# Where VectorE runs the three convolution taps of a channel chunk: spread over a scan step, or in one row behind its scan

## The edit

In half steps 1, 3, 5 and 7 VectorE's order was: tap 0, drive of the next half step, tap 1, scan, tap 2. It is now: drive, scan, tap 0, tap 1, tap 2. The taps themselves, their operands and their semaphores are as they were. The order within the prologue stays.

```diff
             def prepare(u, step):
+                for m in range(EC):
+                    if step == F_X[m] + 1:
+                        for k in range(TAPS - 1):
+                            convolve(u, m, k)
                 if u[1] % 2 == 0:
...
-            def taps(u, step, k):
-                for m in range(EC):
-                    if step == F_X[m] + 1:
-                        convolve(u, m, k)
-
             def unit(u, before=True, own=True, nxt=True):
                 for step in range(SS if own else T_GATE + 1):
...
-                    if nxt:
-                        taps(u, step, 0)
                     at_u, s = at(u, step + 1)
                     if s % 2 == 0 and (own if at_u == u else nxt):
                         drive(at_u, s)
-                    if nxt:
-                        taps(u, step, 1)
                     if own:
                         scan(u, step)
                     if nxt:
-                        taps(u, step, 2)
                         prepare(u, step)
...
             for step in range(SS):
-                for k in range(TAPS - 1):
-                    taps(PROLOGUE, step, k)
                 prepare(PROLOGUE, step)
```

## The program it belongs to

```python
xz = jnp.einsum('bld,ed->ble', h, inproj)
xc, z = jnp.split(xz, 2, axis=-1)
xc = jax.nn.silu(causal_conv(xc, convw, convb))     # 4 taps along l, for each of 512 channels
xdbl = jnp.einsum('ble,fe->blf', xc, xproj)         # split into dt, B, C
...
def step(h, inp):                                   # 16 states for each channel
    h = dA * h + (dt_t * x_t)[..., None] * B_t[:, None, :]
    y = jnp.einsum('ben,bn->be', h, C_t)
...
y = (y + xc * Dp) * jax.nn.silu(z)
return jnp.einsum('ble,de->bld', y, outproj)
```

## The kernel as it stood

| what | value |
|---|---|
| time, median of 3 runs | 4315.09 us (4314.34 to 4323.29) |
| the profiled execution's own time | 4321.6 us |
| its span | 4319.7 us |
| VectorE busy | 3258.1 us (75%) |
| GpSimd busy | 3286.2 us (76%) |
| ScalarE busy | 2393.8 us (55%) |
| TensorE busy, matmuls | 3103.6 us (72%) |
| scan, L869, x1024 | 1693 ns each |
| drive on VectorE, L852, x512 | 910 ns each |
| tap, L814, x384 | 592 ns each |
| weighing on GpSimd, L993, x1024 | 1827 ns each, 606.4 us idle before it, nearly all for VectorE's scan |
| drive on GpSimd, L983, x512 | 1681 ns each, 54.8 us idle before it |

### Profiler output for the unedited kernel

One profiled execution on the slowest core, in us unless ns is written; L12 is line 12 of the kernel. 1 busy time (PEld: TensorE's weight loads), 2 busy tenths in 40 slices (PEclk: granted clock), 3 DMA queues, 4 the chain that ended last, 5 costly groups with the idle time before them and its releaser, 6 DMA issues. The chain is left out here.

```text
span 4319.7 us, 51719 instructions
## 1 busy us (share of the span) xinstructions
PE 3103.6 (72%) x10332; PEld 1841.0 (43%) x10332; DVE 3258.1 (75%) x4225; ACT 2393.8 (55%) x4671; POOL 3286.2 (76%) x2057
## 2 busy tenths in 40 slices
PE   2677777777777777777777777777777774445987
PEld 1344434443444344444444444444444442334775
DVE  1578787878787878787878787878787885886566
ACT  0566565656565656565655655656565662113765
POOL 3488788878887888788878888888888895664376
PEclk8788989889988998899889988998889897556999
DMA  1233334343333343333333433333333333624898
GB/s 55 93 133 116 133 113 140 113 137 115 132 118 135 113 134 119 132 113 133 119 133 113 139 113 132 120 133 113 133 119 133 114 132 113 234 92 141 256 325 292
DMA packets 234154, 591.77 MB, mean 137 GB/s; under 512 B 21569, under 2 KB 147282, under 8 KB 233682
## 3 DMA queue, kind: packets, MB, share of 16 engines
q1 hardware_dynamic: 215890, 540.58, 36.2%
q0 software_dynamic: 18048, 49.31, 3.5%
HBM read 518.45 MB, written 104.77 MB: 144 GB/s over the span
## 5 line engine op out<-in xcount | busy, mean ns | idle before, releaser
L993 POOL TENSOR_TENSOR pr<-hs,grp 128x742 f32<-128x742 f32 x1024 | 1860.1, 1827 | 606.4 <-DVE hs L869 605.1
L471 PE MATMUL y_ps<-pr,ident 128*128 128x371 f32 x4096 | 1657.2, 539 | 478.1 <-POOL pr L993 345.9
L869 DVE TENSOR_TENSOR_SCAN hs<-da,dbx 128x744 f32<-128x744 f32 x1024 | 1715.4, 1693 | 206.2 <-ACT da L631 104.1
L631 ACT ACTIVATE da<-dt,neg_a 128x370 f32<-128x370 f32 x2048 | 1084.2, 562 | 858.6 <-DVE hs L869 849.8
L471 PEld LDWEIGHTS y_ps<-pr,ident 128*128 128x128 f32 x4096 | 825.1, 212 | 1169.5 <-POOL pr L993 592.8
L983 POOL TENSOR_TENSOR dbx<-dtx,grp 128x742 f32<-128x742 f32 x512 | 860.5, 1681 | 54.8 <-DVE dtx L841 54.8
L442 PE MATMUL misc<-u_t,w_in 128*128 128x371 f32 x1024 | 443.8, 562 | 251.8 <-DVE xc L814 150.8
L852 DVE TENSOR_TENSOR dbx<-dtx,b_ps 128x742 f32<-128x742 f32 x512 | 465.7, 910 | 44.3 <-ACT b_ps L641 44.3
L814 DVE SCALAR_TENSOR_TENSOR xc<-misc,vec,xc 128x368 f32<-128x368 f32 (+2 forms) x384 | 227.3, 592 | 334.3 <-ACT xc L556 334.0
L641 ACT ACTIVATE b_ps<-grp 128x371 f32<-128x371 f32 x512 | 243.4, 475 | 333.1 <-DVE dbx L852 294.8
L442 PEld LDWEIGHTS misc<-u_t,w_in 128*128 128x128 f32 x1024 | 213.1, 220 | 468.4 <-DVE xc L814 192.0
(11 more groups left out here) (147 smaller groups left out, 3432.7 us busy)
## 6 DMA issues: line engine op xcount, KB each, us to landing
grp<-rows_dram SPq DMA_DIRECT2D x512, 742.0 KB, 4.0
x_dram<-in_zeros SPq DMA_DIRECT2D x15, 2176.0 KB, 11.7
h_all<-x_dram SPq DMA_DIRECT2D x84, 384.0 KB, 5.5
y_dram<-h_all SPq DMA_DIRECT2D x84, 384.0 KB
w_all<-in_experts SPq DMA_DIRECT2D x8, 2048.0 KB, 20.9
h_all<-h_dram SPq DMA_DIRECT2D x46, 128.0 KB
out<-h_all SPq DMA_DIRECT2D x46, 128.0 KB
h_all<-h_dram SPq DMA_DIRECT2D x3, 1536.0 KB, 7.1
```

What stands on the lines that cost most here:

```text
L471: mm = nc.tensor.matmul(y_ps[:, m, 0:L], ident[:, :], pr[s % NP][:, m, 0:L], start=(n == 0), stop=(n == NS - 1))
L631: a = nc.scalar.activation(da[s % NA][:, m * LP + 1:m * LP + L], dt_[d][:, MC * p + m, 1 - d:L - d], ACT.Exp, scale=neg_a[d][:, MC * p + m ...
L869: nc.vector.tensor_tensor_scan(o, a, b, 0.0, ALU.mult, ALU.add).then_inc(h_done, 1)
L993: nc.gpsimd.tensor_tensor(pr[s % NP][:, :, 0:L], hs[s % NH][:, :, d:d + L], grp[g % NG][:, s % 2, None, :].to_broadcast([128, MC, L]), ALU ...
```

## Forecast, written ahead of the run

VectorE was taken to bound half steps 1 to 7 by waiting for ScalarE's copy out of misc. Terms: -312 +40 +35 -37 = -274 us, with some 10 us taken back by GpSimd: about 4050 us, range 3995 to 4130 us.

## Measured

Change in run time: -7.3%.

The changed kernel takes 4003.24 us (median of 4 runs, 4002.11 to 4005.53) against 4315.16 us of the kernel before beside it: a ratio of 0.9274, 95% interval 0.9258 to 0.929. That is 312 us less. Its profiled span is 4003.7 us, and that of before 4319.7 us.

A forecast was written before the change was run, and what follows sets the result against it.

The forecast's parts named there:

- The main cause: Half steps 1 to 7: drive and scan run in VectorE's idle gap ahead of the first tap, 312 us in 31 units.
- Why the copy came late: On ScalarE, the copy out of misc stands behind a decay that waits for the scan just done.
- What is left in half step 3: Half step 3, whose 3.70 us wait hangs on TensorE behind the gate: 1.3 us left, or 40 us in all.
- What the row costs: On VectorE, three taps in a row take 1.88 us, spread ones add about 1.60: 35 us lost over 124 chunks.
- The SiLU's table load: Half step 8: the decay runs beside the taps, so the 1.28 us load can too; gain some 37 us.
- GpSimd: Nearly full from half step 10 on, it may take back some 10 us.
- The way to a slower end: The copy keeps its distance to the scan as misc is held longer; every wait stays, 4350 us; chance 0.05 slower.

## Looking back

### Why the prediction was right

4050 us was forecast, with a range of 3995 to 4130 us; 4003.24 us was measured. Direction and main mechanism held, but not every step. The gain was 47 us larger than forecast, and the time is only 8 us inside the lower end of the range: what was left of the waits was 20 us less than reckoned, GpSimd took back none of the 10 us set aside for it, and 13 us went in a stretch that the sum left out. Two steps were wrong though the sum does not show it: why the copy comes late in the first two chunks, and what the gain at the SiLU consists of, whose size was right by luck. (A unit is one direction of one sequence, with 32 half steps of one scan each; scan n is that of half step n, and the taps of the four chunks of the next unit stand in half steps 1, 3, 5 and 7.)

**The main cause.** VectorE, which sets the pace in the first eight half steps of a unit, stood idle ahead of the first tap of each chunk, until ScalarE had copied that chunk out of PSUM: 311.7 us in 124 chunks. With a drive (0.91 us) and a scan (1.69 us) moved ahead of the taps, 20.5 us of this are left, and these half steps take 265 us less in all. It is the place behind the scan that brings this, and not the row, the three taps one behind the other: with the row put at the head of the half step alone the wait stayed at 305.9 us and the kernel took 4360 us, 45 us more than before.

**Why the copy came late.** The prediction said that it stands behind a decay on ScalarE, which waits for the scan just done. This held for half steps 5 and 7. With the row at the head and the copy issued ahead of that decay, the wait there went from 1.72 us to nothing or some 0.2 us, and the kernel took 94 us less than with the row at the head alone. For half steps 1 and 3 the order of copy and decay hardly mattered (588.5 against 592.4 us over 31 units); there TensorE's projection comes last. The prediction had named TensorE for half step 3, but its first sentences put the decay down as the cause for all four. Of the 311.7 us, 205 us stood in half steps 1 and 3, so the cause given first was that of a third of the wait. The covering works for either.

**What is left in half step 3.** Reckoned: 1.3 us of waiting in each of 31 units, 40 us. Measured: 1.10 to 1.26 us, but in 13 units only, 15 us, and some 0.35 us in half step 1 of 16 units; 20.5 us were left in all. The term was 20 us too large. The step that failed was to carry a wait of before over into the changed kernel, as if its cause stayed. The wait was 3.70 us in the unit that was read, up to 4.56 us in others, and TensorE had a granted clock below 1 in half steps 0 to 3 of all 31 units (0.90 in that one). In the changed kernel the clock stood at 1.00 there in 17 units, and in none of these did the taps of half step 3 wait; the 13 units that still waited had 0.88. (The first unit, without a gate in half step 2, stands apart: 0.62 and no wait.) What sets the clock from unit to unit was not tested. The Trainium skill (TensorE: Matmul & The Clock Gate, Part 1: The HAM clock gate) names two levels of that clock, 1.2 and 2.4 GHz. The trace agrees: matmuls of the same shape took 475 ns in a stretch granted 1.00, and 823 to 827 ns in one granted 0.51.

**What the row costs.** Reckoned: 0.28 us a chunk, 35 us, because the taps no longer have other work between them. Measured: 1.77 us from a row's start to the next instruction, against 1.52 us that spread taps add (0.52, 0.51 and 0.49 us), so 0.25 us or 31 us. With the row at the head alone, the first eight half steps took 27 us more. This term held.

**The SiLU's table load.** Reckoned: it runs beside the taps and no longer behind them, 37 us. Measured: 39 us between scan 8 and scan 10, and with the taps of half step 7 alone spread again the kernel lost 38 us more than with those of half step 5 alone spread. The sum held, the account did not. The load came no earlier: it started 1.12 us behind the end of scan 7 before and after, and scan 10, which waits for the decay behind the SiLU, started 9.29 us behind scan 7 in either kernel. What changed is how much of that time the taps fill: 1.77 us instead of 0.49 us, with the wait ahead of scan 10 down from 3.05 to 1.77 us. With the row at the head of the half step, where no tap lies behind scan 7, the 9.29 us stayed and the wait was 3.56 us. That the 1.28 us moved are as long as the load is luck. The Trainium skill (ScalarE: Activation LUTs, What ACT_TABLE_LOAD costs) gives about 1283 ns for one load and a drain of about 1380 ns on top. The trace agrees with the load, 1.28 us. It shows no such drain: the load begins 0.02 us behind the decay, and the SiLU 1.29 us behind the load's start, so the measurement decides.

**GpSimd.** Reckoned: nearly full from half step 10 on, it takes back some 10 us. It took back nothing: from scan 10 to scan 20 the 31 units took 763.0 us before and 763.3 us after. That stretch, with GpSimd busy 23.46 of 24.70 us in one unit, is as long as it was and merely starts earlier. For it to give the gain back, GpSimd would have had to enter it with work left over; in the changed kernel it was still idle in the half steps before, busy for 9.44 of 11.63 us from scan 4 to 8 of that unit. This is an argument from one unit, which no run tests.

**What was not reckoned.** Between scan 20 and the next unit another 13 us went. 9 us of them are VectorE's wait for TensorE's product for the next sequence's tokens, 87.4 us before and 78.7 us after.

**The way to a slower end** that the prediction named was that misc, the PSUM bank that every chunk passes through, is held longer and delays the next projection, so that each wait only moves behind the scan. It did not start later: the third tap is the last work ahead of the next scan in both orders, and the projections of half steps 4 and 6 began 0.14 us behind the start of scans 4 and 6 before and after. In half step 5 of one unit of the changed kernel the copy ended at 1941.40 us and was asked for at 1942.07 us. That margin of 0.7 us is all there was.

### What to carry to other kernels

An engine that runs in order should not have a consumer of a slow chain at the head of a step when it has work whose inputs are already there; put the ready work first, and compare its length with the wait, where that wait is seen. To know whether order or grouping brings the gain, move one without the other. And work that starts a long chain on another engine (here the scan of half step 7, behind which ScalarE runs decay, table load and SiLU) is best put ahead of work that this chain does not yet need: the taps then fill its time, 1.28 us in each unit, instead of adding to it.

### What was not expected of the hardware

The granted clock of TensorE depended on an edit of VectorE's order alone: 0.87 over the span before, 0.906 after. The same 4096 matmuls of the state sum, with 429 us of idle time ahead of them instead of 478 us, took 518 ns on the mean instead of 539 ns. The waits of half step 3 go with it, unit by unit, which was seen together but not tested apart. With the taps of half step 5 alone spread again, 21 units behind the first, instead of 13, had the lower clock in half steps 0 to 3, and each of them waited some 1 us or more in half step 3, though nothing in it was changed. A local wait so can cost more than itself, here 24 us on top of 49 us, of which 13 us lie in half steps 0 to 3.
